# Two on-chip transfers as zero fill, and a new order of work at the joint of two transformer blocks

## The diff under test

The zero fills of `q_pad` by VectorE and of `k_pad` by GpSimd go. GpSimd fills `hid[1]` (a quarter of their size) with zeros instead, and two transfers copy it four times into each pad; ScalarE's first write to `hid[1]` waits for them. On TensorE the first item's scores, the turns of items 4 to 7, the first maxima's turn, the second item's scores and the second Q projection are placed before and between the last down products; the first maxima's turn has another PSUM bank. VectorE's order follows, and the first maxima's transfer is queued ahead of the second Q spread.

```diff
 @block.sync
-            sp.wait_ge(s["pad_zero"], 2)
+            zeros = hid[1][:].rearrange("p f b n -> p (f b n)")
+            sp.wait_ge(s["zero_ok"], 1)
+            for to in (q_pad, k_pad):
+                sp.dma_start(to[:].rearrange("p t b n -> p t (b n)"), zeros.unsqueeze(1).broadcast_to((128, 4, B * N)))\
+                    .then_inc(s["pad_zero"], 16)
+
+            sp.wait_ge(s["pad_zero"], 32)
...
-                if b % G == 0 and b // G + 1 < B // G:
+                if b and b % G == 0 and b // G + 1 < B // G:
                     spread_q(b // G + 1)
                 if b % G == 1 and b // G + 1 < B // G:
                     spread_k(b // G + 1)
                 shift(b)
+                if b == 0:
+                    spread_q(1)
...
 @block.tensor
-            def b_down(g):
+            def b_down(g, js=range(G)):
...
-                for j in range(G):
+                for j in js:
...
-                ins.then_inc(s["b_M2"], 1)
+                    if j == G - 1:
+                        ins.then_inc(s["b_M2"], 1)
...
-                nc.tensor.transpose(ps[0:16, 6, 3 * N:4 * N], nm[b % 2][:], ident[:]).then_inc(s["c_NT"], 1)
+                nc.tensor.transpose(ps[0:16, 6 if b else 7, 3 * N:4 * N], nm[b % 2][:], ident[:]).then_inc(s["c_NT"], 1)
...
             project_v(0)
-            b_down(2)
-            pe.wait_ge(s["c_q"], 1)
-            for b in range(G, 2 * G):
-                turn_x(b)
 
             pe.wait_ge(s["aug_in"], 3 * 16)
+            pe.wait_ge(s["c_k"], 1)
             pe.wait_ge(s["b_gelu"], FC * 4)
             pe.wait_ge(s["c_qs"], 16)
             pe.wait_ge(s["c_ks"], 16)
             whole_scores(0)
-            b_down(3)
-            pe.wait_ge(s["c_vinit"], 4)
-            pe.wait_ge(s["c_k"], 1)
-            pe.wait_ge(s["c_h"], 2 * G)
+            b_down(2, range(2))
+            for b in range(G, 2 * G):
+                turn_x(b)
+            b_down(2, range(2, 4))
             turn_maxima(0)
             whole_scores(1)
+            project_q(1)
+            b_down(3)
             pe.wait_ge(s["c_nm"], 1)
-            project_q(1)
             turn_x(LEAD + 1)
             pe.wait_ge(s["c_q"], 2)
             project(1)
...
 @block.scalar
             affine("b_", 1, 1, bank(4))
+            act.wait_ge(s["pad_zero"], 32)
             b_gelus(1)
...
 @block.vector
-            v.memset(q_pad[:].rearrange("p t b n -> p (t b n)"), 0.0).then_inc(s["pad_zero"], 1)
...
-            b_residual(2)
-            statistics(2, 2)
             for r in range(4):
                 maximum(0, r, r)
+            b_residual(2)
             turned_max(0)
-            b_residual(3)
+            statistics(2, 2)
             for r in range(4):
                 maximum(1, r, r)
             front_q(1)
+            b_residual(3)
             statistics(2, 3)
...
 @block.gpsimd
-            p.memset(k_pad[:].rearrange("p t b n -> p (t b n)"), 0.0).then_inc(s["pad_zero"], 1)
+            p.memset(hid[1][:].rearrange("p f b n -> p (f b n)"), 0.0).then_inc(s["zero_ok"], 1)
```

More of the change, by code:

```diff
@@ L146, in build @@
             ident_ok half_ok spare_ok stats_ok film_mm film_one film_ok silu_e silu_one silu_ok
-            ada_mm ada_ok gate_ok  wvp_mm wvp_ok bias_ok bcol_ok pbias_ok pad_zero aug_ok aug_out aug_in maskb_ok c_vinit
+            ada_mm ada_ok gate_ok  wvp_mm wvp_ok bias_ok bcol_ok pbias_ok zero_ok pad_zero aug_ok aug_out aug_in maskb_ok c_vinit
             a_pow a_xn a_xb a_T a_h a_Q a_K a_V a_qT a_kT a_v a_S a_max a_exp a_PT a_pT a_PV a_rden a_res
@@ L970, in turned_max @@
                 dve.wait_ge(s["c_NT"], b + 1)
-                v.tensor_copy(nmT[b % 2][:], ps[0:16, 6, 3 * N:4 * N]).then_inc(s["c_nm"], 1)
+                v.tensor_copy(nmT[b % 2][:], ps[0:16, 6 if b else 7, 3 * N:4 * N]).then_inc(s["c_nm"], 1)
             def normalise(b):
```

## The program it belongs to

```python
# block 0: one head, FiLM from cond
h = film(rmsnorm(x), cond);  Q, K, V = h @ q_w + q_b, h @ k_w + k_b, h @ v_w + v_b
x = x + softmax(Q K^T * D ** -0.5) V @ proj_w + proj_b
h = film(rmsnorm(x), cond);  x = x + gelu(h @ mlp_w1 + mlp_b1) @ mlp_w2 + mlp_b2
# block 1: 16 heads of 8, shift, scale and gate from silu(cond), a padding mask
mod = silu(c) @ ada_w.T + ada_b
h = modulate(layernorm(x));  x = x + gate_msa * (attention(h, mask) @ proj_w.T + proj_b)
h = modulate(layernorm(x));  x = x + gate_mlp * (gelu(h @ fc1_w.T + fc1_b) @ fc2_w.T + fc2_b)
```

## The kernel as it stood

| what | value |
|---|---|
| time, median of 3 runs | 207.74 us (207.51 to 208.64) |
| time of the profiled execution | 207.51 us |
| its span | 205.6 us |
| mean granted TensorE clock | 0.983 |
| TensorE busy | 174.1 us (85%) |
| VectorE busy | 123.3 us (60%) |
| ScalarE busy | 111.8 us (54%) |
| GpSimd busy | 104.2 us (51%) |
| chain that ended last, by engine | PE 71%, DVE 14%, ACT 7% |

### Profiler output for the unedited kernel

One profiled execution on the slowest core, in us unless ns is written; L12 is line 12 of the kernel. 1 busy time (PEld: TensorE's weight loads), 2 busy tenths in 40 slices (PEclk: granted clock), 3 DMA queues, 4 the chain that ended last, 5 costly groups with the idle time before them and its releaser, 6 DMA issues.

```text
span 205.6 us, 5630 instructions
## 1 busy us (share of the span) xinstructions
PE 174.1 (85%) x2218; PEld 132.8 (65%) x2218; DVE 123.3 (60%) x349; ACT 111.8 (54%) x283; POOL 104.2 (51%) x167
## 2 busy tenths in 40 slices
PE   0338999999699998498999999996989789969993
PEld 0334777768367796276777777775777654657693
DVE  5958569978204157545686668669797314276223
ACT  2014686790874651146667765663858766558410
POOL 8689993999910819840044433538162074383000
PEclk9999999999999999859999999999999999999999
DMA  5990000021810200200011001100000000001102
GB/s 128 412 374 11 0 2 5 6 45 38 325 83 0 102 3 2 92 17 5 2 56 56 6 5 56 56 2 5 6 5 6 2 3 2 3 0 51 51 3 102
DMA packets 4134, 10.92 MB, mean 53 GB/s; under 512 B 524, under 2 KB 1116, under 8 KB 3804
## 3 DMA queue, kind: packets, MB, share of 16 engines
q1 hardware_dynamic: 3644, 8.83, 12.0%
q10 hardware_dynamic: 464, 1.73, 2.3%
HBM read 7.24 MB, written 1.09 MB: 41 GB/s over the span
## 4 chain that ended last, share of the span: by engine, by line
PE 71%; DVE 14%; ACT 7%; issue 4%; POOL 1%; DMA 1%; SPq 0%; ACTq 0%; POOLq 0%
PE ps L337 11%; PE ps L289 7%; PE ps L299 7%; PE ps L308 7%; PE ps L281 7%; DVE nm L967 5%; PE ps L402 4%; PE ps L239 4%; PE ps L341 4%; PE ps L227 4%; ACT hT L632 4%; DVE q_pad L808 3%; ACT shared L706 3%; PE ps L331 2%; PE ps L265 2%
## 5 line engine op out<-in xcount | busy, mean ns | idle before, releaser
L967 DVE TENSOR_REDUCE nm<-ps 128x4 f32<-128x512 f32 x64 | 42.0, 683 | 18.8 <-PE ps L337 18.5
L706 ACT ACTIVATE shared<-ps 128x512 f32<-128x512 f32 x64 | 34.5, 597 | 28.0 <-PE ps L341 28.0
L337 PE MATMUL ps<-k_pad,q_pad 32*128 32x128 f32 x512 | 36.9, 291 | 6.6 <-DVE nm L967 3.0
L337 PEld LDWEIGHTS ps<-k_pad,q_pad 32*128 32x128 f32 x512 | 31.4, 194 | 14.8 <-issue 7.1
L341 PE MATMUL ps<-q_pad,k_pad 32*128 32x128 f32 x512 | 36.8, 292 | 0.4 <-ACT oT L716 0.4
L1141 POOL TENSOR_TENSOR gated<-attn,gate 128x128 f32<-128x128 f32 x16 | 7.3, 454 | 52.6 <-ACT attn L722 52.5
L341 PEld LDWEIGHTS ps<-q_pad,k_pad 32*128 32x128 f32 x512 | 31.0, 194 | 1.3 <-issue 1.3
L1056 POOL TENSOR_TENSOR rstd<-var_eps,half 128x4 f32<-128x4 f32 x16 | 16.3, 1022 | 23.1 <-DVE var_eps L831 15.7
L632 ACT ACTIVATE hT<-ps,shift,scale 128x128 f32<-128x128 f32 x48 | 18.1, 463 | 13.3 <-PE ps L227 13.1
L402 PE MATMUL ps<-shared,vx 128*32 128x128 f32 x512 | 17.3, 276 | 0.0
L299 PE MATMUL ps<-hT,W 128*128 128x512 f32 x32 | 15.3, 603 | 1.6 <-ACT hT L632 1.6
(11 more groups left out here) (116 smaller groups left out, 335.3 us busy)
## 6 DMA issues: line engine op xcount, KB each, us to landing
gate<-gates SPq DMA_DIRECT2D x1, 2048.0 KB, 7.1
xs<-x SPq DMA_DIRECT2D x4, 256.0 KB, 9.1
gate<-mask ACTq DMA_DIRECT2D x1, 1024.0 KB, 9.2
q_pad<-apT SPq DMA_DIRECT2D x4, 256.0 KB, 2.4
k_pad<-apT SPq DMA_DIRECT2D x4, 256.0 KB, 2.4
W<-weights SPq DMA_DIRECT2D x1, 768.0 KB, 11.8
out<-xs SPq DMA_DIRECT2D x3, 256.0 KB, 2.3
W<-weights SPq DMA_DIRECT2D x1, 512.0 KB, 10.6
```

The source lines that it names most:

```text
L337: return mm(bank(to)[:, t], q_pad[some, t, b], k_pad[some, t, b], start=True, stop=True, skip_group_check=True)
L706: a(pT[b % 2][:, r], bank(of), ACT.Exp, scale=HD ** -0.5).then_inc(s["c_exp"], 1)
L967: v.tensor_reduce(nm[b % 2][:, 4 * r:4 * r + 4], bank(of), AX.X, ALU.max, negate=True).then_inc(s["c_max"], 1)
```

## Timing with the edit

Change in run time: -4.6%.

The changed kernel takes 198.6 us (median of 4 runs, 198.47 to 198.79), the kernel before 208.17 us (median of 4, 207.51 to 208.64) beside it: a ratio of 0.9543, 95% interval 0.951 to 0.9577. The profiled executions took 207.51 us before (span 205.6) and 198.47 after (span 196.7), so 8.9 us of span have to be found. Between the medians it is 9.6 us, since the profiled execution before was the fastest of its four.

A forecast was written before the change was run, and what follows sets the result against it. Two stretches were taken to set the end: the start and the joint of the two blocks. Gains of 3.0 + 3.6 + 2.5 = 9.1 us, some lost to short waits, gave 199.0 us, range 196.5 to 203.0.

The forecast's parts named there:

- the joint of the blocks: Second stretch said to set the end: before 86.30 us TensorE works only 1.39 of 4.90 us, then 6.85 at granted 0.54.
- The start: Without VectorE's q_pad fill (2.56 to 9.44 us), statistics, norm, transposes and first Q product move up by about 3 us.
- The quarter of x: First 256 KB of x, issued in the same instant as the first weights, estimated to have landed by about 6.2 us.
- The transfers: Two zero-fill copies, 8.4 MB behind the weights, take some 21 us and end near 37, before hid[1]'s write near 48.
- The feared way to slower: The 8.4 MB run at half rate or crowd out other transfers, hid[1] waits some 10 us: 210 us; slower 0.07.
- The wait at the joint: Between the two blocks, the third item's first scores follow the K projection at about 82.7 instead of 86.30: 3.6 us.
- The clock: Behind the joint, with the gap gone the clock stays full; 6.38 us of TensorE at 0.54 shrink to about 3.5.
- from 2.9 to 2.5 us: Clock gain in the third item, counted as 2.5 of 2.9 us because the next maxima's transfer then ends the wait.
- short waits of the third and fourth items: Some of the summed 9.1 us is lost to these waits, giving 199.0 us.

## Looking back

### Why the prediction was right

The forecast was 199.0 us within 196.5 to 203.0, from a sum of 3.0 us at the start, 3.6 us of wait at the joint of the blocks and 2.5 us of clock; the time is 198.6 us.

The main cause is that TensorE, on which most of this kernel's time hangs, lost its waits in two places. At the start it stood behind VectorE's 6.88 us zero fill; with the zero fills moved to two transfers, and nothing else changed, the kernel took 205.26 us against 207.99. At the joint of the blocks it waited 2.14 us for VectorE's copy of the second group's queries and 1.37 us for the first maxima's transfer, which was queued behind a later one, and then ran for 6.85 us mostly at half clock because it had waited; with the new order at the joint alone the kernel took 201.61 us. The two ratios multiply to that of the whole change, 0.9548 against 0.9543.

**The start: 3.0 us said, 2.8 measured.** The quarter of x was expected near 6.2 us and the statistics began at 5.70; the first Q product came 3.6 us sooner. Between medians the fills were worth 2.7 us with the old order at the joint, and 3.0 with the new one (201.61 against 198.6). The claim that a busy TensorE carries all of this on was not quite right. The third group's first scores in block 0's attention were 2.6 us ahead (29.19 against 31.82 us), the second group's had been 3.9 (22.44 against 26.33): a small VectorE operation took 1.86 us instead of 0.23 beside a GpSimd fill that it had missed before (last section). VectorE's fill is the one that stood in the way: it ended at 9.44 us, and the statistics began with its end. GpSimd's, of the same size, ran to 8.46 us, and GpSimd's first step behind the statistics now begins at 7.33, so left in place it would have held that step up by some 1.1 us; no run moved one fill without the other.

**The transfers: said to end near 37 us, ended at 37.4.** They ran at 410 to 430 GB/s, about the rate of the load before them. The feared way to slower, that they crowd out other transfers or hold up the MLP, did not come true: with only the zero fills moved, the first MLP's first down product came at 44.25 us instead of 47.03.

**The wait at the joint: 3.6 us said, 3.7 measured.** This is how much sooner the third item's first scores start, the first work behind the joint. Putting the first maxima's transfer ahead in the queue, by itself, brought them from 86.30 to 85.12 us (204.28 us in all, with the clock full in two executions of four); the rest needs TensorE's and VectorE's new order, since the second K projection otherwise still waits 2.13 us for VectorE's Q copy.

**The clock: 2.5 us said, 2.4 measured.** The third item went from 6.85 us at a granted 0.54 (between the levels of 1.2 and 2.4 GHz, nearly all at the lower) to 4.44 at full clock. That idleness is the cause is shown by the kernel before with three useless products in its waits: the same start of the scores, the same 4.44 us, and 204.83 us in all against 207.99.

**Two small steps missed.** I took off from 2.9 to 2.5 us because the next maxima's transfer would end the wait. It does not. The chain of waits after, from the last residual of the first MLP to the fourth item's scores (start, us, what):

```profile
78.90 0.70 DVE xs L935
79.63 0.87 DVE bn L824 x4
80.50 0.29 DVE agg L827 x4
80.81 0.25 DVE mean L837
81.08 0.61 DVE nm L974
81.69 0.25 issue
81.94 0.34 PE ps L346
...
83.11 1.09 PE ps L340 x8
84.20 0.30 PE ps L346
```

No transfer is in it. That 2.5 came so near is partly luck, because two other things took what I had given to the transfer: at full clock TensorE is busy 3.76 us in this stretch and not 3.5, and it stands still for 0.68 us of it instead of 0.47. The VectorE work that now comes right ahead of the third item's first maximum (the last group's residual and statistics) costs nothing: TensorE resumes (L346 at 81.94) 2.18 us after its first scores at 79.76, and with the useless products, where that work lies elsewhere, it was 2.18 us too (86.57 to 88.75). And I let a few tenths be lost to short waits of the third and fourth items; from the fourth item on the remainder is 112.50 us against 112.45, so nothing was.

### What to carry to other kernels

Price a wait of TensorE twice: by its length, and by the half clock that may follow. It may also not follow: with one wait of 2.13 us left, the mean clock was full in two executions of four. Here 4.9 us in which it worked only 1.39 were followed by 6.85 us at about half clock, and filling them with useless products, without shortening any wait, gave back 2.4 us of the profiled execution.

Where transfers share a queue, look at what stands in front of the urgent one: the first maxima were ready at 79.72 us, and their transfer left at 84.35, behind a spread whose data came later. And a large zero fill need not sit on a compute engine while the transfer engines have slack behind the loads, if its source stays untouched until the last copy lands.

### What the runs showed of the hardware

**A small VectorE operation can last as long as a GpSimd fill.** After the change, VectorE's timeline has the first of three small operations of the silu,

```profile
26.12 1.86 DVE L922 TENSOR_SCALAR cond_s<-cond_e 128x16 f32<-128x16 f32 x1
28.02 0.25 DVE L924 RECIPROCAL cond_r<-cond_s 128x16 f32<-128x16 f32 x1
```

and GpSimd's has

```profile
24.40 3.55 POOL L1101 MEMSET vx<- 128x2048 f32 x2
```

The operation took 0.23 us before the change, where it came at 30.23 us, past all but the last 0.2 us of the large fills of vx (26.87 to 30.43). Now it starts as the second of them does and ends at 27.98 us, when that one does (27.95). With only the zero fills moved it was so too: 1.81 us, to 28.00 us, with the fill's end at 27.97; in a kernel where it came 0.2 us behind the fills (30.48 against 30.28) it took 0.22. TensorE's next scores waited 1.10 us for a VectorE operation behind it. The Trainium skill, on the page "SBUF — State Buffer", section "Who interferes with whom", has a rule that fits: a tensor_scalar can enter a mode with two ports and then shares a port pair with GpSimd, and whoever comes second is blocked until the first is done. The end times agree; no run here moved this fill alone, so the cause is read from the traces and not shown by an experiment.

**On-chip copies ran as fast as the load.** The profile of the first 80 us after (2 us to a figure) shows no step where the weights end, near 16 us, and the copies go on alone:

```profile
GB/s 10 169 317 431 405 391 413 435 420 430 422 418 426 414 422 410 422 217 20 12 66 49 61 29 139 377 401 139 0 0 0 0 261 1 8 0 0 8 0 60
```

Between 16 and 34 us it is 410 to 430 GB/s. The Trainium skill, page "DMA: Bandwidth & Descriptors", section "Where 436 GB/s comes from", puts the limit of transfers within SBUF at 435 GB/s; the trace agrees, with 410 to 430 just under it.

**One short wait can be enough for the half clock, or not.** With a single wait of TensorE of 2.13 us at the joint, the mean granted clock was 1.000 in two executions, 0.992 in one and 0.983 in one, of the same kernel (the first maxima's transfer put ahead in the queue). With only the zero fills moved, the K projection right behind a first wait of 2.14 us was already slow,

```profile
81.03 1.86 PE L333 MATMUL ps<-hc,W 128*128 128x512 f32 x2 [2.14 <-DVE apT L968]
```

while in the kernel before the same projection took 1.13 us, its time at full clock, behind a wait as long. The Trainium skill, page "TensorE: Matmul & The Clock Gate", section "What's actually happening", says that the gate's watch does not start anew with a kernel and that the point of change so varies; the scatter here fits that, but no run shows that it comes from it. What decides it in one execution stays open.
